# Masked weights on VectorE, a split dense span, and reordered layer entries in a two-layer mixture-of-experts kernel

### What is the reference?

```python
# layer 0
c = einsum('btc,oc->bto', x, W_base) + b_base + lora(x, w, As, Bs) * 2
xn = layernorm(c)
abel = gelu(xn @ aw1 + ab1) @ aw2 + ab2               # dense, hidden 1024
moe = top2 of 6 experts of xn                          # routed, hidden 512
nonabel = moe @ expm(gens[0]) @ ... @ expm(gens[3])    # one 256x256 rotation
gate = sigmoid(concat([abel, nonabel]) @ gc_w + gc_b)
x1 = x + c + abel * (1 - gate) + nonabel * gate
# layer 1
masked_w = weight * mask[None]                         # (8, 256, 256)
w_bot = einsum('bg,got->bot', cond, masked_w)          # one matrix for each of 8 batches
c1 = einsum('bnt,bot->bno', x1, w_bot) + bias
h = rmsnorm(c1)
out = x1 + top2 of 14 experts of h + 2 shared experts of h   # shared: dense, hidden 1024
```

### What was edited?

Five things are changed together.

1. Masked weights: the eight chunk products on TensorE and the way through HBM are gone. The masks are loaded as 16 partition groups into two unused rows, the weights with the input feature on the partitions; GpSimd masks them in two operations, one small product spreads the 64 conditions over the partitions, and VectorE makes `wbot` by 64 passes of 128x512, two in each step of layer 0's routed loop from step 9 on. That loop is unrolled on VectorE. The product of the rotation pairs moves into an early step of the routed loop.
2. Loads: the first two queue tiles of routed loop 0 are loaded ahead of the last two expert units; the order of layer 1's unit loads changes, as `wbot` and a scratch area move to other slots.
3. Layer 1's dense work is cut into spans of 4, 4, 1, 3 and 4 tiles, of which the first three run ahead of the routed loop. The last two tiles write to other PSUM banks.
4. Entry 0: the normalisation stands first in VectorE's step, the norms of the generators are four single reductions instead of two double ones, and TensorE waits for them behind its first dense outputs.
5. Entry 1: the first two turns and the first rotation are made inside the last dense block of layer 0, their buffer moves to the end of `znt`, the mixes are spread otherwise, and ScalarE runs one sigmoid at the start of its part.

```diff
-DENSE_BEFORE = (2, 2)
+DENSE_BEFORE = 2
+SPANS = ((0, 4), (4, 4), (8, 1), (9, 3), (12, 4))
+SPANS_BEFORE = 3
...
+MIXES = {8: (0, 1), 9: (2, 3), 10: (4, 5), 11: (6, 7), ("ahead", 3): (8, 9, 10, 11), 12: (12, 13), 13: (14, 15)}
+HOISTED = 2
+NORMS_STEP = (7, 9, 12, 14)
+WACC_FIRST = 9
+ROTATION_STEP = 4
+WEIGHT_LOADS = {2: 3, 3: 3, 4: 3, 5: 3, 6: 4}
...
+            all_scattered(sp, L[0])
+            for t in range(2):
+                load_rows(0, t, t)
             for s in range(6, 8):
                 sp.wait_ge(s_poly, (POLY_WITH_G, POLY_LOW)[s - 6])
                 sp.dma_start(units[:, 8 + s, :], units0[s]).then_inc(s_units0, 16)
...
             def mask_weights():
...
+                for k in range(KC):
+                    pool.wait_ge(s_wc[k], 16 * (TBLOCKS // KC + (TBLOCKS if k == 0 else 0)))
+                    nc.gpsimd.tensor_tensor(wfull[:, k, :, :], wfull[:, k, :, :],
+                                            masks[k].unsqueeze(1).broadcast_to([P, B, D]), ALU.mult).then_inc(s_wmul, 1)
...
+                for a in range(2):
+                    b = first + a
+                    to, of, by = wbot[:, b, :, :], wfull[:, :, g, :], share[:, b * B + g:b * B + g + 1]
+                    if g == 0:
+                        V.tensor_scalar(to, of, by, None, ALU.mult).then_inc(s_wacc, 1)
+                    else:
+                        dve.wait_ge(s_wacc, 2 * (n - 1) + a + 1)
+                        V.scalar_tensor_tensor(to, of, by, to, ALU.mult, ALU.add).then_inc(s_wacc, 1)
...
+                    if l == 0 and 0 <= st.k - WACC_FIRST < B * B // 2:
+                        masked_weights(st.k - WACC_FIRST)
...
-            def masked_weights():
-                pe.wait_ge(s_kron, 1)
-                product(ps[4], PU_[:, 0], PU_[:, 1]).then_inc(s_rp, 1)
-                for q in range(NWCHUNK):
-                    pe.wait_ge(s_wmul, q + 1)
-                    for a in range(2):
...
-                        mm(ps[2 * q + a][:, :], kron, wch[q][:, a * 512:(a + 1) * 512], start=True, stop=True
-                           ).then_inc(s_wmm, 1)
...
             def first_outputs():
 
                 y = L[0]
-                pe.wait_ge(s_norm, NORM_STEPS + 1)
...
+                pe.wait_ge(s_norm, NORM_STEPS + 1)
...
                     for j in range(4):
 
+                        if last and j >= GROUP - HOISTED:
+                            turn_and_rotate(Step(NT, j - (GROUP - HOISTED)))
...
                 if l == 1:
-                    act.wait_ge(L[0].do, NT)
-                    act.wait_ge(s_dabel, NT * DABEL_STEPS)
+                    nc.scalar.activation(gate[:, 0:1], half[:, :], ACT.Sigmoid)
                 unrolled(NT, q + 4, step)
...
             pe.wait_ge(L[1].doc, 1 + GROUP)
-            dense(1, range(1, DENSE_BEFORE[1]))
+            for index in range(1, SPANS_BEFORE):
+                span(index)
             pe.wait_ge(L[1].route, ROUTE_STEPS[1])
             routed(1)
-            dense(1, range(DENSE_BEFORE[1], NBLK), None, True)
+            for index in range(SPANS_BEFORE, len(SPANS)):
+                span(index)
```

More of the change, by code:

```diff
@@ L49 @@
 WARM_UP = 6
-DENSE_BEFORE = (2, 2)
+DENSE_BEFORE = 2
+SPANS = ((0, 4), (4, 4), (8, 1), (9, 3), (12, 4))
+SPANS_BEFORE = 3
+TILES_BEFORE = sum(n for _, n in SPANS[:SPANS_BEFORE])
 EXPERTS = (6, 14)
@@ L339, in two_layers @@
         low_all = ring[:, UNIT:2 * UNIT].rearrange("p (g k c) -> p g k c", g=GENS, k=KC)
[L341 to L345, removed]
+        wfull = units[:, 2:4, :].rearrange("p k (g o) -> p k g o", g=B)
+        masks = [r("b_base"), r("ln_b")]
+        shares = top[:, 0:B, :]
+        share = top[:, B:2 * B, :].rearrange("p b g -> p (b g)")
         zeros1 = units[:, 7, 0:D]
@@ L569, in _, with load_rows @@
             sp.dma_start(eb2_sb, eb2).then_inc(s_eb, 16)
+            sp.wait_ge(L[0].norm, NT)
+            for tb in range(TBLOCKS):
+                k, at = divmod(tb * LANES, P)
+                sp.dma_start(masks[k][at:at + LANES, :], mask1c[0:LANES, tb * D:(tb + 1) * D]).then_inc(s_wc[0], 16)
+            def load_rows(l, s, t):
+                sp.dma_start(q_row[:, s, :], queue[l][bass.ds(t * P, P), :]).then_inc(L[l].qload[s], 16)
+            all_scattered(sp, L[0])
+            for t in range(2):
+                load_rows(0, t, t)
             for s in range(6, 8):
@@ L572, in _, with load_weights @@
                 sp.dma_start(units[:, 8 + s, :], units0[s]).then_inc(s_units0, 16)
[L574 to L580, removed]
+            def load_weights(step):
+                if step == min(WEIGHT_LOADS):
+                    sp.wait_ge(s_prod, 3 * GENS)
+                    sp.wait_ge(s_poly, POLY_CUBE)
+                by_lane = w1c.rearrange("(g l) (tb o) -> l tb g o", l=LANES, o=D)
+                first = sum(n for at, n in WEIGHT_LOADS.items() if at < step)
+                for tb in range(first, first + WEIGHT_LOADS[step]):
+                    k, at = divmod(tb * LANES, P)
+                    sp.dma_start(wfull[at:at + LANES, k, :, :], by_lane[:, tb, :, :]).then_inc(s_wc[k], 16)
             def routed(l):
                 y = L[l]
-                all_scattered(sp, y)
+                if l == 1:
+                    all_scattered(sp, y)
                 def step(st):
-                    if st.has(0):
+                    if st.has(0) and (l == 1 or st.i is not None or st.k >= 2):
                         s, t = st.slot(0), st.tile(0)
                         after(sp, y.qt, st, 0, 2)
-                        sp.dma_start(q_row[:, s, :], queue[l][bass.ds(t * P, P), :]).then_inc(y.qload[s], 16)
-                    if l == 0 and st.i is None and 2 <= st.k < 2 + NWCHUNK:
-                        load_masked(st.k - 2)
+                        load_rows(l, s, t)
+                    if l == 0 and st.i is None and st.k in WEIGHT_LOADS:
+                        load_weights(st.k)
                     if st.has(STORE_LAG + l):
@@ L602, in _ @@
             routed(0)
-            tb = WCHUNK // D
-            for q in range(NWCHUNK):
[L606 to L611, removed]
             sp.wait_ge(L[0].o, PAIRS[0])
             sp.wait_ge(L[0].oc, PAIRS[0])
-            sp.wait_ge(s_wst, 16 * B * NWCHUNK)
+            sp.wait_ge(s_wacc, B * B)
             sp.wait_ge(s_rc, 3)
@@ L913, in routed, with dense @@
                         act.wait_ge(s_unit1[u], 16)
-                    act.wait_ge(y.do, GROUP * DENSE_BEFORE[1])
+                    act.wait_ge(y.do, TILES_BEFORE)
                 pipeline(act, PAIRS[l], STORE_LAG, step)
-            def dense(l, blocks, after_routed, between=None):
-                y = L[l]
+            def dense(blocks):
+                y = L[0]
                 def one(i):
                     for c in range(2 * HC):
-                        if between and c == 4:
-                            between(l)
                         act.wait_ge(y.dh, 2 * HC * i + c + 1)
[L925 to L929, removed]
+                        nc.scalar.activation(hid_col[:, c, :], ps[2 + c % 4][:, :], ACT.Gelu,
+                                             bias=ab1[:, c:c + 1]).then_inc(y.da, 1)
                 if len(blocks) == 1:
@@ L935, in dense, with span @@
                         one(i)
+            def span(index):
+                y, wide = L[1], SPANS[index][1] * P
+                for c in range(2 * HC):
+                    act.wait_ge(y.dh, 2 * HC * index + c + 1)
+                    nc.scalar.activation(hid_col[:, c, 0:wide], ps[2 + c % 4][:, 0:wide], ACT.Silu).then_inc(y.da, 1)
             entry(0)
@@ L945, in _ @@
             act.wait_ge(s_qzero[0], 16)
-            dense(0, range(1, DENSE_BEFORE[0]), False)
+            dense(range(1, DENSE_BEFORE))
             exponentials()
             routed(0)
-            dense(0, range(DENSE_BEFORE[0], NBLK), True)
+            dense(range(DENSE_BEFORE, NBLK))
             entry(1)
@@ L995, in entry, with normalized @@
                 E = EXPERTS[l]
+                def normalized(st):
+                    s, t = st.slot(q + 2), st.tile(q + 2)
+                    dve.wait_ge(y.pow, t * POW_STEPS[l] + 2)
+                    dve.wait_ge(y.stat, (t + 1) * ROW_STEPS[l])
+                    if l == 0:
+                        V.scalar_tensor_tensor(z_all[:, t, :], g_row[:, s, :], rstd[:, s:s + 1], r("ln_b"),
+                                               ALU.mult, ALU.add).then_inc(y.norm, 1)
+                    else:
+                        V.tensor_scalar(z_all[:, t, :], c_row[:, s, :], rstd[:, s:s + 1], None, ALU.mult
+                                        ).then_inc(y.norm, 1)
                 def step(st):
+                    if l == 0 and st.has(q + 2):
+                        normalized(st)
                     if l == 0 and st.has(0):
@@ L1005, in step @@
                                                          ALU.mult, ALU.add, accum_out=row_sum[:, s:s + 1]))
[L1006 to L1015, removed]
```

(110 more changed lines are left out.)

128 lines of the change are left out of this document (64 added, 64 removed).

### What does the profiler show before the change?

How to read it: one execution, slowest core, us unless ns; L and a number is a source line. 1 busy time by engine, 2 the same in 40 slices (tenths; PEclk the granted TensorE clock), 3 DMA queues, 4 the chain that set the end, 5 groups by cost and what they waited for, 6 DMA issues and landing times. The chain is left out here.

```text
span 666.9 us, 16967 instructions
## 1 busy us (share of the span) xinstructions
PE 645.0 (97%) x5671; PEld 504.3 (76%) x5672; DVE 326.0 (49%) x868; ACT 257.1 (39%) x523; POOL 179.0 (27%) x239
## 2 busy tenths in 40 slices
PE   8999999989999999999989999979999999999997
PEld 6766678779999999848568857467788877885756
DVE  6555896636454454416277845013444444441063
ACT  2566312212222222120226652215776677763120
POOL 3541577006000000177204315750000000003770
PEclk9999999989999999999999999998999999999999
DMA  8999342473222222189940043622222222211361
GB/s 315 395 396 301 111 142 104 147 247 111 71 64 78 63 79 63 51 222 320 407 175 1 2 190 129 234 94 58 65 63 64 77 72 63 63 51 62 106 190 50
DMA packets 58083, 91.61 MB, mean 137 GB/s; under 512 B 9537, under 2 KB 49089, under 8 KB 54721
## 3 DMA queue, kind: packets, MB, share of 16 engines
q1 hardware_dynamic: 51904, 74.39, 32.8%
q0 software_dynamic: 6144, 16.79, 7.9%
HBM read 58.65 MB, written 32.51 MB: 137 GB/s over the span
## 5 line engine op out<-in xcount | busy, mean ns | idle before, releaser
L1772 PEld LDWEIGHTS ps<-z_all,ring 128*64 128x64 f32 (+1 forms) x3088 | 151.2, 150 | 8.0 <-issue 3.8
L1772 PE MATMUL ps<-z_all,ring 128*64 128x64 f32 (+1 forms) x3088 | 153.8, 235 | 0.0
L736 POOL DMA_INDIRECT z_all<-answer,pos_i x32 | 31.3, 979 | 292.0 <-DMA answer<-z_all 282.9
L1840 PE MATMUL ps<-units,ring 128*128 128x256 f32 x384 | 84.1, 379 | 0.8 <-DVE res L1376 0.8
L1823 PE MATMUL ps<-znt,units 128*128 (+1 forms) x192 | 83.6, 593 | 0.5 <-DVE res L1376 0.5
L1840 PEld LDWEIGHTS ps<-units,ring 128*128 128x128 f32 x384 | 72.9, 190 | 13.7 <-issue 2.9
L711 POOL DMA_INDIRECT queue<-z_all,pos_i x64 | 65.2, 1018 | 53.3 <-issue 18.9
L1794 PE MATMUL ps<-units,z_all 128*64 x312 | 73.9, 380 | 0.0
L1791 PE MATMUL ps<-units,z_all 128*128 x296 | 71.4, 385 | 0.2 <-issue 0.2
L1823 PEld LDWEIGHTS ps<-znt,units 128*128 128x128 f32 x192 | 36.3, 190 | 45.0 <-issue 43.9
L891 ACT ACTIVATE z_all<-z_all 128x512 f32<-128x512 f32 x37 | 23.3, 630 | 108.9 <-DVE z_all L1343 108.9
(11 more groups left out here) (191 smaller groups left out, 898.5 us busy)
## 6 DMA issues: line engine op xcount, KB each, us to landing
units<-in_units SPq DMA_DIRECT2D x24, 1024.0 KB, 10.3
z_all<-queue SPq DMA_DIRECT2D x76, 128.0 KB, 2.1
answer<-z_all SPq DMA_DIRECT2D x76, 128.0 KB, 1.7
queue<-units SPq DMA_DIRECT2D x1, 4992.0 KB, 16.7
queue<-ring SPq DMA_DIRECT2D x1, 4736.0 KB, 27.9
units<-in_x_cols SPq DMA_DIRECT2D x4, 512.0 KB, 11.4
res<-in_x_rows SPq DMA_DIRECT2D x4, 512.0 KB, 13.7
units<-in_w1c SPq DMA_DIRECT2D x4, 512.0 KB, 4.7
```

What stands on the lines that cost most here:

```text
L736: nc.gpsimd.indirect_dma_start(to, None, answer[l], bass.IndirectOffsetOnAxis(pos_i[:, k, t:t + 1].bitcast(U32), 0)).then_inc(y.gather[t / ...
L1772: i = mm(ps[2 + s][to, c * P + a * SEG[l]:c * P + (a + 1) * SEG[l]], q_w1[:, s, a, at:at + SEG[l]], q_col[:, s, k, of], start=(k == 0), st ...
L1840: m = mm(ps[6 + j % 2][:, 0:D], hid_col[:, c, j * P:(j + 1) * P], units[:, u, at:at + D], start=(c == 0), stop=(c == 2 * HC - 1))
```

### How fast was the old version?

| | before |
|---|---|
| time, median of 3 executions (lowest to highest) | 670.19 us (670.08 to 671.09) |
| the profiled execution: its time / the span in its trace | 668.71 us / 666.9 us |
| TensorE matmul busy (share of the span) | 645.0 us (97%) |
| TensorE weight load busy | 504.3 us (76%) |
| VectorE busy | 326.0 us (49%) |
| ScalarE busy | 257.1 us (39%) |
| GpSimd busy | 179.0 us (27%) |
| mean granted clock of TensorE | 0.992 |

### What was expected?

TensorE, busy for 645.0 of 666.9 us, was taken as the bound. Gains of 7.0 + 2 + 2.3 + 1 + 4.5 less 2 for stalls made 14.8 us off 670.2, so 655.4 us, range 647.5 to 662.

### What happened to the run time?

Run time went down by 2.7%.

The changed kernel takes 652.12 us (median of 4, 651.05 to 652.93) against 670.13 us: ratio 0.9733, 95% interval 0.9708 to 0.9759, so 18.0 us faster. The profiled execution took 652.93 us, with a span of 651.0 us; it was the slowest of the four, and that of before one of the fastest, so the two traces differ by 15.9 us and not by 18.0.

A forecast was written before the change was run, and what follows sets the result against it.

The forecast's parts named there:

- The products are worth 7.0 us, all on the path: Between routed tiles and dense blocks: eight 128x512 products that spread the conditioned weights leave TensorE, 7.0 us off.
- The 64 passes fit into VectorE's time in the routed loop, with 2 us of stalls: Layer 0's routed loop: two passes a tile take 1.5 us, VectorE 3.2 of 3.5 us; stalls cost 2 us.
- Loading two queue tiles ahead of the last expert units gives 2 us: Start of routing 0: TensorE loses 2.3 us in 138 to 142; the earlier loads should give 2 us.
- The hoisted rotations and the early sigmoid table give 2.3 us: Start of entry 1: TensorE loses 2.3 us in 342 to 346; both together should give 2.3 us.
- The norms in entry 0 give 1 us: Entry 0: the changed norms give perhaps 1 us.
- Layer 1's dense tile 8: Moved from the end to before routing 1: 7.0 us saved, loop some 2 us later, gather level with TensorE; 4.5 us.
- a dearer tile: Tile 8 alone ahead of layer 1's routed loop: costs more than 7.0 us, as its products are only 128 wide.
- the hole was not filled: Before routing 1: 2.9 of 3 us idle in 446 to 449, lower clock after; tile 8 moves into it.
- The way to a slower kernel: Routed loop: VectorE's waits and register loads unhidden, 4.0 not 3.5 us in 32 steps (16 us), about 673 us; slower 0.05.

### Why was the prediction right?

The forecast was 655.4 us with a range of 647.5 to 662; measured were 652.12 us against 670.13, so the range holds it and the gain is 18.0 us where 14.8 were forecast. The main cause of the gain is that eight float32 products of 128x512 left TensorE, which is busy for 97% of the span: 6.9 us by the trace, and leaving them out of the old kernel alone gave 664.07 against 670.31 us. Of the steps around it several missed in size or in cause, and the misses mostly cancelled, which was luck. In the two traces, which differ by 15.9 us, the terms came out as follows, with the forecast's in brackets: products 6.9 (7.0), the rest of routed loop 0 2.0 (0, as 2 for the early loads less 2 for stalls), entry 0 2.4 (1), start of entry 1 1.8 (2.3), the dense tile moved ahead of layer 1's routed loop 3.2 (4.5), less 0.3 that no term covers. The further 2.1 us of the 18.0 lie in which executions were profiled.

- *The products are worth 7.0 us, all on the path.* Right. Removed alone they gave 6.2 us, with 1.0 us of a wait that this removal brought in.
- *The 64 passes fit into VectorE's time in the routed loop, with 2 us of stalls.* Right that they fit: two passes take 1.41 us a tile, VectorE is busy for 11.4 of 15 us, and an undisturbed step takes 3.73 us before and after (the forecast's 3.5 us a tile was too low). The stalls came from elsewhere. One GpSimd masking operation of 4.52 us held a VectorE copy for 4.74 instead of 0.69 us, and TensorE behind it lost 2.1 us in one step. With the masking cut to almost nothing that step took 3.83 instead of 5.85 us, the loop was 1.5 us shorter and the kernel took 650.46 us. The forecast had no term for GpSimd. The old kernel masked in four operations of about 2.6 us, which held three copies for 1.46 to 2.48 us and cost TensorE only 0.3 us. So the 2 us of stalls came out right in size by luck, for a cause that the forecast didn't name.
- *Loading two queue tiles ahead of the last expert units gives 2 us.* The cause was wrong. With these loads put back the changed kernel took 651.91 us, no more than with them. TensorE had waited for the fourth tile of the queue, not for one of the first two: it was requested behind 1 MB of weights and masks. That step lost 4.4 us, 2.3 of them idle and the rest mostly at a lower granted clock, so the forecast's size, the idle time alone, was too small as well. Moving the masked loads one step later in the old kernel removed this hole and gave 2.6 us (668.87 to 666.29), part of it lost again to smaller holes. In the changed kernel the hole is gone too; its loads there are about half as many bytes in smaller pieces, which would explain it, but no run tried that.
- *The hoisted rotations and the early sigmoid table give 2.3 us.* 1.8 us came, none of it from the hoisting: with the rotations put back behind the dense block the stretch took 33.26 us, with them hoisted 33.22, in the old kernel 35.03. The gain came with ScalarE no longer waiting for VectorE's last dense output and with its table load of 1.28 us moved under the dense block. By TensorE's waits the first looks like 1.2 us and the second like 0.5; neither was taken away alone.
- *The norms in entry 0 give 1 us.* Undersized: 2.4 us. TensorE's waits for the normalised rows fell from 2.6 to 0.3 us in all, with the normalisation first in VectorE's step, and the wait of 0.3 us for the norms is gone; a new one of 0.6 us for ScalarE stands there. This was only read from the traces, and no part of it was tried alone.
- *Layer 1's dense tile 8, moved from the tail to ahead of the routed loop, gives 4.5 us: 7.0 saved, 2 for a later loop, the rest for a late gather.* Right in kind, too high: in the trace the routed loop starts 2.7 us later against its predecessor, TensorE's tail is 8.0 us shorter, and 1.8 us are given back at the end, where VectorE now waits for the gather. With 0.3 us in the loop that leaves 3.2 us. With the tile put back the kernel took 655.25 us, 3.1 more. The forecast saw that the gather would come level with TensorE; it passed it. Of the 8.0 us only 6.9 are the tile, as with the tile put back the tail took 55.4 us instead of 56.5 before; the other 1.1 came with other PSUM banks for the last tiles, which the forecast left out. Its reason for a dearer tile, products only 128 wide, counted for little: 7.0 us against 6.9. And the hole was not filled: TensorE still idles 1.87 us there (3.70 and 1.61 before), and the granted clock is 0.57 in 442 to 446.
- *The way to a slower kernel,* that VectorE's register loads and waits add to its passes, didn't happen. (Its 673 us doesn't follow from the forecast's terms: 670.2 less 7.0 and 4.5 and plus 16 is 674.7.) Before, VectorE idled 15.9 us in 24 steps ahead of its weight copies with no releaser in sight; after, with passes queued in front of them, this group shows none, as the next lines show.

VectorE by shapes in 172 to 262 us, before and then after (busy us and mean ns, then idle us and what ended it):

```profile
L1323 DVE COPY ring<-units 128x1024 f32 x24 | 16.7, 694 | 15.9 <-issue 15.9
L1354 DVE TENSOR_TENSOR z_all<-ps,z_all 128x256 f32<-128x256 f32 x25 | 10.6, 425 | 23.0 <-PE ps L1791 23.0
```

```profile
L1340 DVE SCALAR_TENSOR_TENSOR units<-units,top 128x512 f32<-128x512 f32 x42 | 29.5, 744 | 0.0
...
L1359 DVE COPY ring<-units 128x1024 f32 x24 | 16.4, 685 | 0.0
L1394 DVE TENSOR_TENSOR z_all<-ps,z_all 128x256 f32<-128x256 f32 x24 | 10.2, 425 | 20.7 <-PE ps L1826 20.7
```

The added passes took idle time that had been charged to "issue", and the wait for TensorE's outputs stayed at 21 to 23 us in 24 steps: VectorE still has slack there.

### What carries over to other kernels?

Where one engine is busy for 97% of the span, work taken off it can pay nearly in full (here 6.2 of 6.9 us) if the engine that gets it keeps an idle share in every step: count its operations for one step of the loop. Idle time marked "issue" may be available; here 15.9 us of it were, which only the trace after showed. A third engine can hold the one that gets the work: look at the longest single operation that runs beside it, and compare it with the slack of one step. When a load comes late, find which one it is by its place in the in-order queue and by the wait and the bytes issued right ahead of it, before crediting any reordering near it. When work is moved out of the tail, look at once at what ends second there; here the gather then ended the kernel, 1.8 us later against TensorE than before.

### What did the runs show of the hardware?

A GpSimd operation on SBUF held VectorE's fast SBUF-to-SBUF copy (1024 columns in 0.69 us, the time of 512 columns from PSUM) until it ended: the copy started at 153.09 and ended at 157.83, 0.55 us after GpSimd's operation (152.76 to 157.28). The other masking operation (141.72 to 146.25) met such a copy only at its end (145.63, 1.17 us instead of 0.69, again 0.55 us behind). VectorE's additions from PSUM at 142.91 (0.69 us) and 144.87 (0.42 us), inside that same operation, ran at their usual length. The Trainium skill, SBUF — State Buffer, section "Who interferes with whom", says that a VectorE copy in a 2-port mode and a GpSimd instruction exclude each other for a whole instruction, and that a VectorE instruction with at most one SBUF input outside these modes isn't affected; this case's traces agree on both, by the four durations above.

After some idle stretches TensorE worked at the lower of its two clock levels for a while. In the old kernel the mean granted clock was 0.63 in 142 to 146 us (0.50, that is 1.2 GHz, in 142 to 143.5), behind an idle time of 2.3 us, and eight products took 3.19 instead of 1.89 us; the idle time was about half of the 4.4 us lost in that step. The same wait didn't always bring it: in entry 1 of the old kernel the clock stayed at 1.00 in 343.8 to 350 us behind an idle time of 1.80 us, and with only the eight products left out it was 0.55 in 343 to 346 us behind one of 1.79 us at the same instruction.
